# GpSimd makes the identity and packs one group's keys; the projections of an attention front are reordered

### Which function is being tuned?

```python
xn = layernorm(x)
q, k, v = xn @ wq.T + bq, ctx @ wk.T + bk, ctx @ wv.T + bv      # 16 heads of 8
p = softmax(where(mask == 0, -inf, q @ k.T / sqrt(8)))
x = x + (p @ v) @ wo.T + bo
h = silu(layernorm(x) @ gate_w[e] + gate_b[e]) * (layernorm(x) @ up_w[e] + up_b[e])
x = x + sum_e weights[:, e] * (h @ down_w[e] + down_b[e])       # weights: softmax of the top 2 of 4
```

### What was edited?

The identity is built by GpSimd in a tile of its own, and the constants' DMA leaves it out. x is transposed ahead of the first projection, into two banks, and group 0's queries are projected whole, second in the order. Group 2's keys (`APART`) are copied out of PSUM by ScalarE with the bias added, and GpSimd makes their `qkhi` and `qkpack` from that copy. The packs of group 1 move in between the two halves of unit 0's `tops`. Unit 0's first half of transposed probabilities is copied by VectorE, not by ScalarE. The warming matmuls go from 20 and 2 x 1 to 18.

```diff
-SCALAR_HALVES = 1
+SCALAR_HALVES = 0
-PROJ = [(1, 0), (1, 1), (0, 0), (0, 1), (1, 2), (0, 2), (1, 3), (0, 3)]
+PROJ = [(1, 0), (0, 0), (1, 1), (0, 1), (1, 2), (0, 2), (1, 3), (0, 3)]
+APART = PROJ[4]
-FRONT_WARM, GAP_WARM, EARLY_WARM, TAIL_WARM = 20, 1, 2, 8
+FRONT_WARM, EARLY_WARM, TAIL_WARM = 18, 2, 8
...
-            sp.dma_start(cst[:, :], consts).then_inc(s_cst, 16)
+            sp.dma_start(cst[:, C_LO:C_ALL], consts[:, C_LO:C_ALL]).then_inc(s_cst, 16)
...
+            pool.wait_ge(s_pset, 2)
+            pool.affine_select(ident, one[:, :].to_broadcast([P, P]), pattern=[[1, P]], compare_op=ALU.is_equal,
+                               fill=0.0, base=0, channel_multiplier=-1).then_inc(s_ident, 1)
...
+            def pack_keys():
+                n, g = APART
+                pool.wait_ge(s_full, 1)
+                pool.tensor_scalar(qkhi[:, g, n, :], kfull[:, :], cst[:, C_LO + n:C_LO + n + 1], None, ALU.mult).then_inc(s_khi, 1)
+                pool.wait_ge(s_khi, 1)
+                pool.tensor_tensor(qkpack[:, g, n, :], kfull[:, :], qkhi[:, g, n, :].bitcast(F32), ALU.subtract).then_inc(s_kpack, 1)
+
+            pack_keys()
             for g in range(1, G):
                 pool.wait_ge(s_pack, packed(0, g))
                 by_head(pool, g, 0, HG, 0).then_inc(s_qhp, 1)
                 if g == 1:
                     key_bias(1)
-            pool.wait_ge(s_late_pack, 1)
...
-            for n, g in PROJ[0:6]:
+            for n, g in PROJ[0:4]:
                 low_rows(n, g)
+
+            def copy_keys():
+                n, g = APART
+                act.wait_ge(s_proj, projected(n, g))
+                act.activation(kfull[:, :], proj_bank[n, g], ACT.Identity, bias=bqk_sb[:, 0, n, g:g + 1]).then_inc(s_full, 1)
+
+            copy_keys()
...
+                    if (u, half) == (0, 0):
+                        low_rows(*PROJ[5])
...
-            copy_xnT(0)
-            pack(*PROJ[0])
-            copy_xnT(1)
-            for n, g in PROJ[1:3]:
+            for t in range(QT):
+                copy_xnT(t)
+            dve.wait_ge(s_cst, 16)
+            for n, g in PROJ[0:2]:
                 pack(n, g)
...
-            pack(*PROJ[3])
...
+                    if u == 0 and half == 0:
+                        for n, g in PROJ[2:4]:
+                            pack(n, g)
...
             keep_warm(FRONT_WARM, warm_bank)
+            pe.wait_ge(s_ident, 1)
+            for t in range(QT):
+                transpose_xn(t)
             pe.wait_ge(s_wqk, 1)
             pe.wait_ge(s_ctx, 16)
             project(*PROJ[0])
-            pe.wait_ge(s_cst, 16)
-            transpose_xn(0)
-            project(*PROJ[1])
-            keep_warm(GAP_WARM, idle_bank)
-            pe.wait_ge(s_xnT, 1)
-            transpose_xn(1)
             pe.wait_ge(s_wqk, 2)
-            project(*PROJ[2])
-            keep_warm(GAP_WARM, idle_bank)
-            pe.wait_ge(s_xnT, 2)
-            project(*PROJ[3])
-
+            pe.wait_ge(s_xnT, QT)
+            for n, g in PROJ[1:4]:
+                project(n, g)
             pe.wait_ge(s_pack, packed(1, 0))
-            pe.matmul(late_bank, wqk[:, 0, 0, :, :].rearrange("p q c -> p (q c)"), xnT[:, P:S],
-                      start=True, stop=True).then_inc(s_late, 1)
             project(*PROJ[4])
```

More of the change, by code:

```diff
@@ L65, in program @@
         cst = sb("cst", [P, C_ALL])
-        ident = cst[:, C_ID:C_ID + P]
+        ident = sb("ident", [P, P])[:, :]
         w4 = sb("w4", [P, 4, P])
@@ L84, in program @@
         qkhi = sb("qkhi", [P, G, 2, S], F32R)
+        kfull = sb("kfull", [P, S])
         qkpack = sb("qkpack", [P, G, 2, S], F32R)
@@ L126, in program @@
         ovb, misc = [bank[6], bank[7]], bank[7]
-        xnT_bank, v_bank, warm_bank, idle_bank = bank[4], bank[3], bank[4], bank[1]
-        late_bank = bank[6][:, S:S + P]
+        xnT_bank, v_bank, warm_bank = [bank[4], bank[1]], bank[3], bank[4]
         inverse_bank, value_bank = bank[3], [bank[4], bank[0]]
@@ L150, in program @@
         s_raw = [sem(f"wraw_loaded{r}") for r in range(RAW_RING)]
-        s_pset, s_third = sem("pool_constants_made"), sem("epsilon_tuples_made")
+        s_pset, s_third, s_ident = sem("pool_constants_made"), sem("epsilon_tuples_made"), sem("identity_made")
         s_stat, s_var, s_rstd, s_xn = sem("stats_made"), sem("variance_made"), sem("rstd_made"), sem("xn_made")
@@ L155, in program @@
         s_qkhi, s_pack = sem("qk_low_rows_rounded"), sem("qk_packed")
-        s_late, s_late_lo, s_late_pack = sem("late_projected"), sem("late_low_rows_rounded"), sem("late_packed")
+        s_full, s_khi, s_kpack = sem("keys_copied"), sem("keys_low_rows_rounded_pool"), sem("keys_packed_pool")
         s_warm, s_rspread = sem("warm_set"), sem("last_inverses_repeated")
@@ L188, in blocks, with projected @@
             return (3 * P, 5 * P) if expert_of(m)[1] == PAIRS - 1 else (4 * P, 6 * P)
+        def projected(n, g):
+            return PROJ.index((n, g)) + 1
         def packed(n, g):
-            return PROJ.index((n, g)) + 1
-        def width(n, g):
-            return P if (n, g) == (0, 0) else S
+            return [p for p in PROJ if p != APART].index((n, g)) + 1
         def by_head(engine, g, j0, j1, qt):
@@ L327, in low_rows @@
             def low_rows(n, g):
-                act.wait_ge(s_proj, packed(n, g) if g < G - 1 else len(PROJ))
-                w = width(n, g)
-                act.activation(qkhi[:, g, n, 0:w], proj_bank[n, g][:, 0:w], ACT.Identity, bias=bqk_sb[:, 1, n, g:g + 1],
+                act.wait_ge(s_proj, projected(n, g) if g < G - 1 else len(PROJ))
+                act.activation(qkhi[:, g, n, :], proj_bank[n, g], ACT.Identity, bias=bqk_sb[:, 1, n, g:g + 1],
                                scale=cst[:, C_LO + n:C_LO + n + 1]).then_inc(s_qkhi, 1)
[L335 to L340, removed]
-            for n, g in PROJ[0:6]:
-                low_rows(n, g)
+            for n, g in PROJ[0:4]:
+                low_rows(n, g)
+            def copy_keys():
[3 more added lines that the diff above has]
+            copy_keys()
             def exponentials(u):
@@ L383, in _ @@
                         low_rows(n, g)
-                    low_rows_late()
                 if 1 <= u <= SCALAR_HALVES:
@@ L467, in pack @@
             def pack(n, g):
[L469 to L472, removed]
+                dve.wait_ge(s_qkhi, packed(n, g) if g < G - 1 else len(PROJ) - 1)
+                dve.scalar_tensor_tensor(out=qkpack[:, g, n, :], in0=proj_bank[n, g],
+                                         scalar=bqk_sb[:, 0, n, g:g + 1], in1=qkhi[:, g, n, :].bitcast(F32),
                                          op0=ALU.add, op1=ALU.subtract).then_inc(s_pack, 1)
[L475 to L480, removed]
             def copy_xnT(t):
                 dve.wait_ge(s_tx, t + 1)
-                dve.tensor_copy(xnT[:, t * P:(t + 1) * P], xnT_bank[:, t * P:(t + 1) * P]).then_inc(s_xnT, 1)
+                dve.tensor_copy(xnT[:, t * P:(t + 1) * P], xnT_bank[t][:, 0:P]).then_inc(s_xnT, 1)
             def make_values():
@@ L573, in _ @@
                     make_values()
-                if u < 2:
-                    for n, g in PROJ[4 + 2 * u:6 + 2 * u]:
+                if u == 0:
+                    pack(*PROJ[5])
+                if u == 1:
+                    for n, g in PROJ[6:8]:
                         pack(n, g)
-                if u == 1:
-                    pack_late()
             half0(UNITS - 2)
@@ L718, in project @@
             def project(n, g):
-                moving, w = ctx_sb if n else xnT, width(n, g)
-                pe.matmul(proj_bank[n, g][:, 0:w], wqk[:, n, g, :, :].rearrange("p q c -> p (q c)"), moving[:, 0:w],
+                moving = ctx_sb if n else xnT
+                pe.matmul(proj_bank[n, g], wqk[:, n, g, :, :].rearrange("p q c -> p (q c)"), moving[:, :],
                           start=True, stop=True).then_inc(s_proj, 1)
@@ L724, in transpose_xn @@
                 pe.wait_ge(s_xn, t + 1)
-                pe.transpose(xnT_bank[:, t * P:(t + 1) * P], xn[:, t, :], ident).then_inc(s_tx, 1)
+                pe.transpose(xnT_bank[t][:, 0:P], xn[:, t, :], ident).then_inc(s_tx, 1)
             def keep_warm(count, dst):
@@ L768, in score @@
                     if qt == 0:
-                        pe.wait_ge(s_pack, max(packed(0, g), packed(1, g)))
+                        for n in range(2):
+                            if (n, g) == APART:
+                                pe.wait_ge(s_kpack, 1)
+                            else:
+                                pe.wait_ge(s_pack, packed(n, g))
                 if (u, half) == (1, 1):
@@ L796, in weigh_values @@
                 if u == 0:
-                    pe.wait_ge(s_pack, len(PROJ))
-                    pe.wait_ge(s_late_pack, 1)
+                    pe.wait_ge(s_pack, len(PROJ) - 1)
                     pe.wait_ge(s_vaug, 1)
@@ L853, in _ @@
                 if u == 0:
+                    project(*PROJ[5])
```

(2 more changed lines are left out.)

### What did one profiled run look like?

One profiled execution on the slowest core, in us unless ns is written; L12 is line 12 of the kernel. 1 busy time (PEld: TensorE's weight loads), 2 busy tenths in 40 slices (PEclk: granted clock), 3 DMA queues, 4 the chain that ended last, 5 costly groups with the idle time before them and its releaser, 6 DMA issues.

```text
span 138.8 us, 3196 instructions; the slowest of 8 cores (135.1 to 138.8 us)
## 1 busy us (share of the span) xinstructions
PE 132.4 (95%) x1089; PEld 125.0 (90%) x1089; DVE 99.9 (72%) x273; ACT 116.0 (84%) x250; POOL 99.7 (72%) x79
## 2 busy tenths in 40 slices
PE   7997899999999999999999999999999999999990
PEld 5575687776999999999999999999999999999990
DVE  0599999976378976858666786677657677765692
ACT  4559999967799988999989799989888999897650
POOL 4466999963199997788988687978685898877100
PEclk9999999999999888899988888888888998888998
DMA  4639930433017687644799654556566465100001
GB/s 78 163 51 303 324 124 0 120 115 112 0 28 194 197 213 165 205 131 139 206 234 282 204 167 154 146 176 164 175 159 186 131 212 159 54 0 0 5 0 38
DMA packets 8800, 19.14 MB, mean 138 GB/s; under 512 B 1224, under 2 KB 3024, under 8 KB 8784
## 3 DMA queue, kind: packets, MB, share of 16 engines
q1 hardware_dynamic: 8784, 18.94, 48.1%
HBM read 18.80 MB, written 0.14 MB: 136 GB/s over the span
## 4 chain that ended last, share of the span: by engine, by line
PE 86%; DVE 7%; DMA 2%; POOL 1%; issue 1%; SPq 1%; ACT 0%; DVEq 0%; ACTq 0%
PE bank L904 16%; PE bank L907 16%; PE bank L905 16%; PE bank L931 8%; PE bank L924 8%; PE bank L925 8%; PE bank L786 5%; PE bank L802 3%; PE bank L774 2%; DMA ctx_sb<-in_ctxT 2%; DVE qkpack L471 2%; DVE bank L524 2%; POOL qhead L201 1%; DVE qhead L201 1%; PE bank L720 0%
## 5 line engine op out<-in xcount | busy, mean ns | idle before, releaser
L294 POOL TENSOR_TENSOR wlo<-wraw,whi 128x768 fp32r<-128x768 f32 (+1 forms) x44 | 80.7, 1835 | 19.8 <-ACT whi L432 18.9
L670 DVE SCALAR_TENSOR_TENSOR bank<-bank,wbias,gact 128x256 f32<-128x256 f32 x84 | 37.3, 488 | 28.3 <-ACT gact L410 28.1
L904 PE MATMUL bank<-xhi,whi 128*128 128x256 f32 x172 | 51.3, 298 | 0.0
L907 PE MATMUL bank<-xlo,whi 128*128 128x256 f32 x172 | 51.2, 298 | 0.0
L905 PE MATMUL bank<-xhi,wlo 128*128 128x256 f32 x172 | 51.1, 297 | 0.0
L410 ACT ACTIVATE gact<-bank,wbias 128x256 f32<-128x256 f32 x88 | 37.2, 478 | 10.5 <-PE bank L907 10.1
L904 PEld LDWEIGHTS bank<-xhi,whi 128*128 128x128 f32 x172 | 36.1, 210 | 0.1
L907 PEld LDWEIGHTS bank<-xlo,whi 128*128 128x128 f32 x172 | 36.1, 210 | 0.0
L905 PEld LDWEIGHTS bank<-xhi,wlo 128*128 128x128 f32 x172 | 36.0, 210 | 0.0
L432 ACT ACTIVATE whi<-wraw 128x768 fp32r<-128x768 f32 (+1 forms) x41 | 34.8, 850 | 0.0
L687 DVE TENSOR_TENSOR hlo<-bank,hhi 128x512 fp32r<-128x512 f32 x40 | 27.3, 682 | 0.2
(11 more groups left out here) (125 smaller groups left out, 133.3 us busy)
## 6 DMA issues: line engine op xcount, KB each, us to landing
wraw<-in_wpair SPq DMA_DIRECT2D x40, 384.0 KB, 3.8
wraw<-in_wlast SPq DMA_DIRECT2D x4, 320.0 KB, 3.7
mixb<-shares SPq DMA_DIRECT2D x1, 512.0 KB, 5.7
mask_sb<-in_mask SPq DMA_DIRECT2D x2, 128.0 KB, 3.7
x<-in_x SPq DMA_DIRECT2D x1, 128.0 KB, 2.6
w<-in_wts SPq DMA_DIRECT2D x1, 128.0 KB, 2.7
ctx_sb<-in_ctxT SPq DMA_DIRECT2D x1, 128.0 KB, 3.4
w<-in_wts SPq DMA_DIRECT2D x2, 64.0 KB, 5.6
```

The lines of the kernel that those rows point to most:

```text
L294: pool.tensor_tensor(lo[:, 0:w], raw[:, 0:w], hi[:, 0:w].bitcast(F32), ALU.subtract).then_inc(s_w, 1)
L670: ins = dve.scalar_tensor_tensor(out=dst, in0=src, scalar=bias, in1=gate, op0=ALU.add, op1=ALU.mult)
L904: pe.matmul(dst, hi, xhi[:, :], start=True, stop=False)
L907: return pe.matmul(dst, hi, xlo[:, :], start=False, stop=True)
```

### How fast was the old version?

| what | value |
|---|---|
| time, median of 3 runs | 141.6 us (141.44 to 143.11) |
| profiled execution, its own time | 140.74 us |
| its span on the slowest core | 138.8 us |
| PE / PEld busy | 132.4 us (95%) / 125.0 us (90%) |
| ACT busy | 116.0 us (84%) |
| DVE busy | 99.9 us (72%) |
| POOL busy | 99.7 us (72%) |
| chain that ended last | PE 86%, DVE 7%, DMA 2%, POOL 1% |

### Did it help?

Change in run time: +0.52%.

The changed kernel took 142.5 us (median of 21 runs, 141.77 to 145.32) against 141.75 us for the kernel before (21 runs). The ratio is 1.0052 with a 95% interval of 1.0034 to 1.0070: slower by 0.74 us (0.0052 x 141.75), and the interval goes from 0.48 to 0.99 us. By the bound of 2% this is no change, but it is clear of the noise. Only the first 36 us are: there the granted clock was 1.00 on all eight cores in both traces.

A forecast was written before the change was run, and what follows sets the result against it. TensorE was taken to bound nearly throughout from unit 3's scores on, with VectorE and GpSimd ahead. Unit 3's mask at 14.55 instead of 14.20 us, 0.35 us later, passed on about one for one, gave 141.9 us; range 140.6 to 142.9 us.

The forecast's parts named there:

- the sum: Unit 3's head mask on GpSimd: 14.55 us against 14.20 us before, 0.35 us later, giving 141.9 us.
- the front: Chain of waits ahead of unit 3's scores: VectorE's packs and row maxima, then GpSimd's head masks; unit 3's mask 0.35 us later.
- Unit 1's mask: GpSimd's head mask, behind VectorE's packs (10.35 us) and GpSimd's key packing (10.2 us): would end near 11.45 us.
- The start: Unit 0's head masks on VectorE: would start near 7.6 us instead of 8.02 us.
- Unit 3's mask: GpSimd's head mask: would begin at about 14.55 us instead of 14.20 us, 0.35 us later.
- GpSimd's own order: On GpSimd, a 1.04 us mask, 1.08 us key bias and two more masks also bring unit 3's mask to about 14.55 us.
- The other side: Strongest opposing case, at unit 3: begins 0.7 us earlier, 140.9 us; faster by over 2% had chance 0.03.
- The rival: Unit 1 had slack, VectorE's lost pack and the 0.4 us earlier start come through: 140.9 us; no chance of its own.
- the pack that VectorE lost: Group 2's key pack, 476 ns by its mean, leaves VectorE and pulls unit 3's start earlier.
- the shift: From unit 3's scores at 15.30 us on, mostly TensorE: a moved start reaches the end about one for one.

### Why the sum held at the front and a term behind it was missing

The main cause of the slower kernel is that two pieces of work, group 1's packs on VectorE and the packing of group 2's keys on GpSimd, both stand ahead of unit 1's head mask and end within 0.1 us of each other. Unit 1's mask starts 2.82 us behind unit 0's instead of 1.34 us, and unit 3's 6.90 us behind instead of 6.18 us. With the packs put back ahead of unit 0's maxima and the keys given back to VectorE, unit 3's was 6.52 us behind, with one of the two edits alone 6.7 or 7.0 us. So 0.38 us of the 0.72 us is theirs. The other 0.34 us is about one pack, of group 1's keys, which no longer delays unit 0's masks but those behind them; the earlier start, 0.15 to 0.34 us, pays for it at best. A pause of VectorE farther behind adds 0.29 us. In time, the kernel with both edits, whose trace has no such pause either, took 0.9994 of the kernel before (0.9962 to 1.0026) against 1.0052 (1.0034 to 1.0070) for the changed one.

- **The start.** The forecast was that unit 0's head masks would begin 0.4 us earlier, since x is transposed early and group 0's queries are projected second. Over the eight cores the mean went from 8.49 to 8.15 us, 0.34 us. It moved the way that was forecast, but its size is not shown: without one late core of the kernel before it is 0.15 us, there is one trace of that kernel, and no run put the old order of the projections back.
- **Unit 1's mask.** Forecast was that the packs moved behind half of unit 0's maxima would end near 10.35 us and GpSimd's key packing near 10.2 us, from a start at 7.6 us, which is 2.75 and 2.6 us behind the start. On core 7 they ended at 11.00 and 10.90 us from a start at 8.25 us: 2.75 and 2.65 us. This held, and so did its consequence, two locks of nearly equal height (a lock is work that must end before the mask can start): with the packs alone put back ahead of unit 0's maxima the mask gained 0.1 to 0.2 us, with the keys alone given back to VectorE nothing (2.90 us), with both 1.12 us.
- **Unit 3's mask.** Forecast was 14.55 us, 0.35 us later than before and 6.95 us behind the start at 7.6 us. The distance measured is 6.90 us. Start and distance together make 0.72 - 0.34 = 0.38 us, or 0.57 us without the late core. By VectorE's packs this held. The forecast gave GpSimd's own order as a second reason for the same time, and that was added up wrong: behind the mask that ends near 11.45 us, the key bias (1.08 us) and one more mask (1.04 us) leave it free at 13.57 us, one mask earlier than 14.55 us. In the trace of core 7 GpSimd was free at 14.17 us and idled until VectorE's packs ended at 15.07 us. The sum did not depend on it.
- **The other side.** The rival, 0.7 us earlier at unit 3, took it that unit 1 had slack. It had none: on core 7 VectorE idled 0.26 us for unit 1's scores, which had waited for that mask. So the pack that VectorE lost was worth almost nothing: with it back on VectorE, alone, unit 3's mask was only 0.08 us later than in the changed kernel.
- **What was missing.** The prediction said that behind this point the copy of unit 0's first half of transposed probabilities, given to VectorE, should change little, and that the shift reaches the end one for one. The stretch from unit 3's first score to the first expert product grew from 19.64 to 19.93 us. The missed term is a pause of 0.31 us in VectorE's stream ahead of unit 4's first maximum. With one instruction more at the head of VectorE's program, where it has nothing to do, and the copy still on VectorE, the stretch was 19.64 us on all cores. So it was not the copy's work: the edit had changed where VectorE's instructions stand in its program. With 0.29 us more, the forecast of 0.3 us slower (141.9 against 141.6 us) becomes 0.6 us; 0.74 us was measured. The range, 140.6 to 142.9 us, held the result with this term and without it, so the time alone does not judge the step.

GpSimd took 0.94 and 0.73 us for the two steps of the key pack, and ScalarE 0.48 us for the copy ahead of them; VectorE does the pack in one instruction of 0.48 us behind a ScalarE rounding of 0.57 us. The GPSIMD Engine Reference of the Trainium skill, section "4.1 Engine selection", gives elementwise work with two inputs to VectorE, calls GpSimd about twice as slow in it, and says that GpSimd has no port to PSUM. For the subtraction the trace shows 0.73 against 0.48 us, a factor of 1.5, though VectorE's instruction also adds the bias. That GpSimd needs ScalarE's copy out of PSUM rests on the page alone: no run here lets it read there.

Of the pause it is shown that it costs 0.29 us in the changed kernel, and that it is tied to the place in the program: it stands ahead of VectorE's 53rd instruction in both kernels with 52 instructions ahead of unit 4's first maximum, with the copy back on ScalarE, which leaves 51 ahead, a smaller one of 0.18 us stands again at the 53rd, and none shows in the five kernels with 53 or more. Why the same place costs nothing in those is not shown, nor what the chip does there. In the stretch of 18 to 20 us the DMA view of the changed kernel, core 1, has two packets of instruction queues (queue: packets, MB, share of 16 engines):

```profile
q8 instruction: 1, 0.02, 2.8%
q14 instruction: 1, 0.01, 1.4%
```

The one of q14 lies between 19.5 and 19.7 us there, between 18.0 and 18.3 us with one instruction more and between 17 and 18 us with four. The page "Runtime: NRT & Kernel Launch" of the Trainium skill, section "Instruction fetch mechanics", says that a sequencer fetches its program in blocks of 256 instructions by a DMA queue of its own and that crossing a block is mostly hidden. That the packet moves with the program's head on this core fits such a fetch. But no row ties it to VectorE, in the changed kernel it comes behind the pause, and on core 6 of the kernel with one instruction more it lies at 19.4 to 19.6 us, where VectorE has no pause either. So whether the pause is such a crossing stays open.

### What carries over to other kernels?

When work moves to an idle engine, look at what stands behind it in that engine's order: 1.75 us of key packing on GpSimd, where nothing was urgent before, held the head mask as long as the delayed packs on VectorE did. Two pieces of work that end at the same time ahead of a third hide each other; undoing one shows next to nothing (0.2 us and -0.08 us here), undoing both gives 0.38 us, so test them together as well as alone. And before a small difference is put down to the work that was moved, shift the program by one idle instruction: a run that removes the moved work also moves everything behind it. Here the run that gave the copy back to ScalarE took the 0.29 us away (19.66 us), and by itself would have blamed the copy.

### What did the runs show of the hardware that was not expected?

One instruction more in an idle stretch at the head of VectorE's program made 0.29 us vanish some 18 us later, on all eight cores alike, and a program one instruction shorter moved the pause by one instruction. The distances inside a core repeat to 0.02 us over cores and chips (6.90 to 6.91 us in nearly every core of four kernels), while the landing of x moved by up to 0.8 us between cores (VectorE's first instruction at 2.86 to 3.62 us). For changes of this size the distances in the trace decide long before the times do: the intervals of the experiments were 0.6 to 1.1 per cent wide.
